# Two modulation rows that share the partitions in one set of TensorE products, and 48 warm-up transposes for 44

**Profiler page.** One profiled execution on the slowest core, in us unless ns is written; L12 is line 12 of the kernel. 1 busy time (PEld: TensorE's weight loads), 2 busy tenths in 40 slices (PEclk: granted clock), 3 DMA queues, 4 the chain that ended last, 5 costly groups with the idle time before them and its releaser, 6 DMA issues.

```text
span 312.3 us, 4235 instructions; the slowest of 8 cores (310.5 to 312.3 us)
## 1 busy us (share of the span) xinstructions
PE 303.3 (97%) x1450; PEld 255.3 (82%) x1450; DVE 223.6 (72%) x393; ACT 184.7 (59%) x351; POOL 129.0 (41%) x113
## 2 busy tenths in 40 slices
PE   7799999999999999999999999999999999999993
PEld 7788888888888888888878888888887999888882
DVE  2778897878888867968888867759777857333334
ACT  3168578668768585866486785855881446353210
POOL 1143844899564546546365645543510210000002
PEclk9799999999999999999999999999999999999999
DMA  6992982177552952466152451300410009500003
GB/s 178 305 318 50 284 211 91 56 227 147 183 184 71 306 174 84 147 225 201 36 194 76 165 167 38 134 1 2 146 56 0 2 6 286 215 0 3 0 2 136
DMA packets 12695, 39.90 MB, mean 128 GB/s; under 512 B 1792, under 2 KB 2048, under 8 KB 12160
## 3 DMA queue, kind: packets, MB, share of 16 engines
q1 hardware_dynamic: 12240, 39.21, 40.6%
q10 hardware_dynamic: 432, 0.40, 0.4%
HBM read 38.55 MB, written 1.05 MB: 127 GB/s over the span
## 4 chain that ended last, share of the span: by engine, by line
PE 94%; DMA 2%; issue 1%; DVE 1%; SPq 1%; POOL 0%; POOLq 0%
PE bank L1000 87%; DMA w_int<-wmod_cols 2%; PE bank L1016 2%; PE bank L1130 1%; PE bank L1078 1%; PE bank L1227 1%; PE bank L1139 1%; SPq L297 1%; PE bank L1110 1%; POOL res L435 0%; PE bank L1106 0%; PE bank L1081 0%; PE bank L1126 0%; POOLq L77 0%; DVE hF L980 0%
## 5 line engine op out<-in xcount | busy, mean ns | idle before, releaser
L1000 PE MATMUL bank<-hT_hl,w_hl 128*128 128x512 f32 (+1 forms) x676 | 153.4, 382 | 0.0
L1000 PEld LDWEIGHTS bank<-hT_hl,w_hl 128*128 128x128 f32 x676 | 123.3, 188 | 24.9 <-issue 0.6
L369 POOL TENSOR_TENSOR w_hl<-wqkv_raw,w_hl 128x512 fp32r<-128x512 f32 x48 | 61.8, 1301 | 33.9 <-ACT w_hl L456 29.6
L1000 PE MATMUL bank<-wo_hl,v_hl 128*128 128x512 f32 x208 | 50.0, 390 | 0.0
L487 ACT ACTIVATE bank<-bank,neg_max 128x512 f32<-128x512 f32 x62 | 40.7, 657 | 11.4 <-DVE neg_max L700 11.4
L1000 PE MATMUL bank<-k_hl,q_hl 128*128 128x512 f32 x192 | 46.1, 389 | 0.0
L1000 PEld LDWEIGHTS bank<-wo_hl,v_hl 128*128 128x128 f32 x208 | 38.9, 188 | 8.0
L700 DVE TENSOR_REDUCE neg_max<-bank 128x1 f32<-128x512 f32 x64 | 41.7, 686 | 0.8 <-PE bank L1000 0.6
L1000 PEld LDWEIGHTS bank<-k_hl,q_hl 128*128 128x128 f32 x192 | 36.0, 188 | 7.5
L390 POOL TENSOR_TENSOR wo_hl<-wo_raw,wo_hl 128x512 fp32r<-128x512 f32 x16 | 20.6, 1298 | 30.1 <-ACT wo_hl L470 30.1
L395 POOL TENSOR_TENSOR v_hl<-v_sum,v_hl 128x512 fp32r<-128x512 f32 x15 | 19.5, 1297 | 25.2 <-ACT v_hl L517 25.1
(11 more groups left out here) (136 smaller groups left out, 387.2 us busy)
## 6 DMA issues: line engine op xcount, KB each, us to landing
w_int<-wffn SPq DMA_DIRECT2D x15, 768.0 KB, 6.4
wqkv_raw<-wqkv SPq DMA_DIRECT2D x15, 512.0 KB, 5.8
wqkv_raw<-wqkv SPq DMA_DIRECT2D x18, 256.0 KB, 3.9
wo_raw<-wo SPq DMA_DIRECT2D x16, 256.0 KB, 3.6
hF<-wmod_rows SPq DMA_DIRECT2D x3, 1024.0 KB, 7.7
wqkv_raw<-wffn SPq DMA_DIRECT2D x3, 768.0 KB, 5.5
w_int<-wmod_cols SPq DMA_DIRECT2D x4, 512.0 KB, 9.3
res<-x SPq DMA_DIRECT2D x4, 256.0 KB, 4.5
```

The lines of the kernel that those rows point to most:

```text
L369: return pool.tensor_tensor(w_hl[:, h % 2, LO, cols], wqkv_raw[:, h % 2, a, :, :].rearrange("p k n -> p (k n)"), as_f32(w_hl[:, h % 2, HI, ...
L1000: ins = pe.matmul(out_, lhsT_hl(left), rhs_hl(right), start=start and n == 0, stop=stop and n == len(passes) - 1)
```

**Old kernel.**

| what | us |
|---|---|
| time, median of 3 runs (lowest to highest) | 314.64 (313.35 to 314.83) |
| the profiled execution's own time | 314.12 |
| its span on the slowest core (4); all cores | 312.3; 310.5 to 312.3 |
| TensorE matmuls busy on core 4 | 303.3 (97% of the span) |
| VectorE, ScalarE, GpSimd busy | 223.6, 184.7, 129.0 |
| load of the `cb` weights issued; VectorE's first read of them | 97.93; 107.72 |
| loads of modulation rows into `hF` and `w_int`, issue to landing, lowest and highest of four | 7.3; 13.8 |

**Computes.**

```python
mod = (silu(c) @ wmod).reshape(8, 6, 1, -1)          # 512 x 3072 weights
sa, ca, ga, sb, cb, gb = (mod[:, i] for i in range(6))
ga, gb = (sign(g) * maximum(abs(g), 0.25) for g in (ga, gb))
h = layernorm(x) * (1 + ca) + sa
x = x + ga * attention(h, w_qkv, w_o)                # 512 tokens, 16 heads of 128
h = layernorm(x) * (1 + cb) + sb
x = x + gb * (down(silu(gate(h)) * up(h)))           # weights given as integers with scales, hidden size 1408
```

**Patch.** The weights of `sb` and `cb` are loaded in two halves: `hF` holds in its lower 64 partitions a half of the rows of `sb`, and in its upper 64 the same half of `cb` (two transfers for each load). VectorE adds up both loads, eight blocks in all as before, in one `part`, by the columns of `c_pair`, which ScalarE copies from `silu(c)` at the start. One set of four products in unit 8 takes the place of the two sets in units 6 and 8; its right side is `halves`, two columns that select the lower and the upper partitions. One VectorE addition writes `mod2` in place of two. The number of warm-up transposes, a hardware loop over four, goes from 44 to 48.

```diff
 RSQRT_A, RSQRT_B = 0.703952253, 2.38924456
 HALLEY = 0.375 * RSQRT_A
-WARM_UP = 44
+WARM_UP = 48
...
-ROW_GA, ROW_SB, ROW_CB, ROW_GB = range(4)
+ROW_GA, PAIR_0, PAIR_1, ROW_GB = range(4)
+MOD_GA, MOD_SB, MOD_CB, MOD_GB = range(4)
...
-PART_UNIT = {ROW_GA: -1, ROW_SB: 5, ROW_CB: 7, ROW_GB: 9}
+PART_UNIT = {ROW_GA: -1, PAIR_0: 5, PAIR_1: 7, ROW_GB: 9}
 PART_OF = {u: r for r, u in PART_UNIT.items()}
+ROWS_DONE = (ROW_GA, PAIR_1, ROW_GB)
...
             def load_row(r):
-                sp.dma_start(row_in[r][:, :, :], wmod_rows[r, :, :, :]).then_inc(d_row[r], 16)
+                if r not in (PAIR_0, PAIR_1):
+                    sp.dma_start(row_in[r][:, :, :], wmod_rows[(MOD_GA, MOD_GB)[r > PAIR_1], :, :, :]).then_inc(d_row[r], 16)
+                    return
+                from_ = slice((r - PAIR_0) * F, (r - PAIR_0 + 1) * F)
+                sp.dma_start(row_in[r][0:F, :, :], wmod_rows[MOD_SB, from_, :, :]).then_inc(d_row[r], 16)
+                sp.dma_start(row_in[r][F:P, :, :], wmod_rows[MOD_CB, from_, :, :]).then_inc(d_row[r], 16)
...
             act.activation(cS[:, :], cT[:, :], ACT.Silu).then_inc(s_cs, 1)
             act.preload_act_table(ACT.Exp)
+            act.wait_ge(s_cs, 1)
+            for n in range(2):
+                for into in (slice(0, F), slice(F, P)):
+                    act.activation(c_pair[into, n, :], cS[n * F:(n + 1) * F, :], ACT.Copy).then_inc(s_cpair, 1)
...
             def row_part(r, blocks=range(KT)):
 
-                dve.wait_ge(d_row[r], 16)
-                if r:
-                    dve.wait_ge(s_row, r)
+                pair = r in (PAIR_0, PAIR_1)
+                by = (lambda j: c_pair[:, r - PAIR_0, j:j + 1]) if pair else (lambda j: cS[:, j:j + 1])
+                dve.wait_ge(d_row[r], 32 if pair else 16)
+                if pair:
+                    dve.wait_ge(s_cpair, 4)
+                if r in (PAIR_0, ROW_GB):
+                    dve.wait_ge(s_row, 1 if pair else 2)
                 total = part if r else ps[BANK_SUM][:, :]
-                if 0 in blocks:
-                    dve.tensor_scalar(total, row_in[r][:, 0, :], cS[:, 0:1], None, ALU.mult).then_inc(s_part, 1)
                 for j in blocks:
-                    if j == 0:
+                    if j == 0 and r != PAIR_1:
+                        dve.tensor_scalar(total, row_in[r][:, 0, :], by(0), None, ALU.mult).then_inc(s_part, 1)
                         continue
                     dve.wait_ge(s_part, KT * r + j)
-                    dve.scalar_tensor_tensor(total if j < KT - 1 else part, row_in[r][:, j, :], cS[:, j:j + 1], total,
+                    dve.scalar_tensor_tensor(total if j < KT - 1 else part, row_in[r][:, j, :], by(j), total,
                                              ALU.mult, ALU.add).then_inc(s_part, 1)
 
             def part_lo(n):
@@ -787,10 +804,11 @@
                 dve.tensor_tensor(part_hl[:, LO, :], part, as_f32(part_hl[:, HI, :]), ALU.subtract).then_inc(s_partlo, 1)
 
             def row_finish(r):
-                dve.wait_ge(s_row, r + 1)
-                if r in (ROW_SB, ROW_CB):
-                    kind = SHIFT if r == ROW_SB else SCALE1
-                    dve.tensor_scalar(mod2[:, kind, :], ps[BANK_SUM][:, 0:KT], float(kind == SCALE1), None, ALU.add).then_inc(s_rowdone, 1)
+                dve.wait_ge(s_row, ROWS_DONE.index(r) + 1)
+                if r == PAIR_1:
+                    dve.tensor_tensor(mod2[:, :, :].rearrange("p a k -> p k a"),
+                                      ps[BANK_SUM][:, 0:2 * KT].rearrange("p (k a) -> p k a", k=KT),
+                                      shift_scale0[:, :].unsqueeze(1).broadcast_to([P, KT, 2]), ALU.add).then_inc(s_rowdone, 1)
                     return
...
+            for n in range(2):
+                for kind in range(2):
+                    dve.memset(halves[n * F:(n + 1) * F, kind:kind + 1], float(n == kind)).then_inc(s_halves, 1)
             dve.wait_ge(s_const, 4)
...
-                if ends is not None:
+                if ends in ROWS_DONE:
...
             def query_sums(u):
 
                 pe.wait_ge(s_sumlo, u + 1)
-                if u - 1 in PART_OF:
+                if PART_OF.get(u - 1) in ROWS_DONE:
                     if PART_OF[u - 1] == ROW_GA:
                         pe.wait_ge(s_guard, 2)
                     else:
-                        pe.wait_ge(s_rowdone, PART_OF[u - 1] + 1)
+                        pe.wait_ge(s_rowdone, ROWS_DONE.index(PART_OF[u - 1]) + 1)
...
                     pe.wait_ge(s_part, KT * (r + 1))
+                    pe.wait_ge(s_halves, 4)
                     for k in range(KT):
-                        ins = pe.matmul(ps[BANK_SUM][:, k:k + 1], part[:, k * P:(k + 1) * P], ones[:, :], start=True, stop=True)
+                        ins = pe.matmul(ps[BANK_SUM][:, 2 * k:2 * k + 2], part[:, k * P:(k + 1) * P], halves[:, :], start=True, stop=True)
...
-                if u - 1 in PART_OF:
+                if PART_OF.get(u - 1) in ROWS_DONE:
                     modulation_row(u, PART_OF[u - 1])
```

More of the change, by code:

```diff
@@ L114, in adaln_block @@
         cS = sb("cS", [P, KT], f32)
+        c_pair = sb("c_pair", [P, 2, KT], f32)
+        halves = sb("halves", [P, 2], f32)
         mod1 = sb("mod1", [P, KT, 2], f32)
@@ L161, in adaln_block @@
         d_out = [sem(f"d_out{n}") for n in range(len(PIECES))]
-        s_const, s_ones, s_cs = sem("s_const"), sem("s_ones"), sem("s_cs")
+        s_const, s_ones, s_cs, s_cpair, s_halves = (sem("s_const"), sem("s_ones"), sem("s_cs"), sem("s_cpair"),
+                                                    sem("s_halves"))
         s_colpart, s_cols, s_mod1 = sem("s_colpart"), sem("s_cols"), sem("s_mod1")
@@ L311, in _ @@
                 load_wo(h)
-            load_row(ROW_SB)
+            load_row(PAIR_0)
             sp.dma_start(sg_col[:, :], scale_gate).then_inc(d_scale, 16)
@@ L320, in _ @@
                     load_wv(u + 3)
-                if u in PART_OF and ROW_SB <= PART_OF[u] < ROW_GB:
+                if u in PART_OF and PAIR_0 <= PART_OF[u] < ROW_GB:
                     sp.wait_ge(s_part, KT * (PART_OF[u] + 1))
```

**Outcome.** Change in run time: -0.52%.

| what | before | after |
|---|---|---|
| median of 10 runs each, us | 314.25 | 312.46 |
| ratio after to before, 95% interval | | 0.9948 (0.9929 to 0.9967) |
| the profiled execution's own time | 314.12 | 311.86 |
| span of the slowest core; all cores | 312.3; 310.5 to 312.3 | 310.1; 309.0 to 310.1 |

A forecast was written before the change was run, and what follows sets the result against it. The prediction took TensorE to bound the head loop: 314.64 us less 0.81 for the set and 0.9 for the start gives 312.9 us, between 311.6 and 314.6.

The forecast's parts named there:

- TensorE runs back to back in the head loop, so what leaves it counts in full: Head loop: TensorE runs products back to back and is the bound, so time taken away on it counts in full.
- The set is worth 0.81 us: Head loop: the four products on `part` that go, from 105.67 us to the next projection at 106.48, save 0.81 us.
- A second column costs nothing: Head loop: the remaining set of four products keeps its four weight blocks and gets a second column, which should cost nothing.
- A core that pauses long falls to half the clock, and that costs 1.3 us: Start: after pauses like core 4's 1.73 us, half clock for about 3 us; 1.3 us separates cores 4 and 5.
- Four more transposes leave 1.15 us of pause, so the fall goes; I count 0.9 us: Start: four transposes take 0.58 us of the pause, leaving 1.15; the fall likely goes, counted as 0.9 of 1.3 us.
- the start: Second term, on the warm-up pause before the first columns: a gain of 0.9 us, less sure than the first term.
- The second paired load may come late and hold VectorE: Load issued at 97.93 us, read at 107.72: if late, VectorE stalls and holds the next head's scores, about 315.8 us.

**Why the prediction was mostly right, and which step missed.**

The forecast was 312.9 us; measured were 312.46 us as the median and 0.9948 (0.9929 to 0.9967) of the kernel before. The main cause of the gain is the set of four products on `part`, one of the two that summed the rows `sb` and `cb` over the partitions, which went from TensorE: 0.95 us, in every profile. Of the first comparison's 1.6 us that leaves some 0.7 us, as much as the 0.6 us of its interval. Between the two profiled executions the slowest core gained another 0.8 us before the first head's sum over queries, at the start. The later runs did not give it back dependably: the whole change measured 0.9976 on one other chip and 0.9951 on another.

- **"TensorE runs back to back in the head loop, so what leaves it counts in full": right.** The unit (the pass of the loop over one head) that held the set went from 14.78 to 13.83 us, the length of its neighbours. From the first head's sum over queries to the last head's, the 24 profiled cores with both sets took 192.00 to 192.08 us and the 56 with one set 190.97 to 191.07 us. With the rows changed alone and 44 transposes kept, the kernel took 0.9971 of the kernel before on one chip and 0.9961 on another.
- **"The set is worth 0.81 us": the term was too small.** It was read from the start of the set to the start of the next group. The next group pays 0.15 us more (3.03 for 2.88 us of twelve matmuls), and the distance between two like events on either side of it gives 0.95 us. With the pause filled in both kernels by 60 transposes, the ratios are 0.9975 without the changed rows and 0.9943 with them, on two chips, 1.0 us apart.
- **"A second column costs nothing": right.** The remaining set has 0.95 us of matmuls and makes a unit of 14.78 us, with one column as with two.
- **"A core that pauses long falls to half the clock, and that costs 1.3 us": right in the mechanism, while the price varies.** In ten profiles with 80 cores, 16 fell before 16 us, and all 16 had paused 1.56 us or more between the warm-up and the first column; of the 61 that paused less none fell. Three cores paused 1.56, 1.56 and 2.67 us and did not fall, so in these profiles a long pause went before every fall but did not always bring it. By the number of warm-up transposes, 6 of 8 cores fell with 32, 7 of 24 with 44, 3 of 32 with 48 and none of 16 with 60. From the first column to the second head's sum, 15 of the 16 cores that fell took 40.1 to 40.4 us, and one, which fell for twice as long, 41.5 us; the others took 38.4 to 39.4 us. A fall thus costs about 0.8 to 1.7 us, least beside cores that waited for VectorE on the way (0.36 us on core 5 of the kernel before). Of the 1.3 us between cores 4 and 5 that the prediction took for the price, 0.9 us was the fall. With the warm-up cut to 32 transposes the kernel took 315.11 us.
- **"Four more transposes leave 1.15 us of pause, so the fall goes; I count 0.9 us": this step missed, in its size.** It took one core's pause in one execution for that of every core and run. The pause is the arrival of the weights (first column at 9.05 to 10.99 us on the cores that waited for them) less the end of the warm-up, which moves with the moment at which the pace of the transposes doubles (4.3 to 7.7 us in the kernel before). Both differ from core to core and from run to run, and the slowest of eight cores sets the time. So 48 transposes only make the fall rarer. Alone in the kernel before they gave 0.9991 (0.9979 to 1.0003); on one chip, the rows with 44 and with 48 gave 0.9961 and 0.9951, 0.3 us apart and not clear of the scatter. A smaller slip lies in the mean of 6.42/44 = 0.146 us for one transpose. That mixes two paces, 0.21 us and later 0.11 us, and the ones that are added run at the later pace: 0.44 us for four, not 0.58. On core 4 that would have left 1.29 us instead of 1.15, still less than any pause before a fall.
- **Why the sum was near all the same.** That is in part luck. The set was put 0.14 us too low, the start too high for the runs that changed the transposes alone (0.3 us), and the forecast set out from 314.64 us, the median of three runs, where ten gave 314.25. In the first comparison 0.9 us for the start was near the 0.7 us that was left for it: the profile of the kernel after had no fall on any core, and in five of its ten runs no core was over 310.3 us. In the later comparisons a core near 312 us was the usual case: the whole change measured 0.9976 in one, with falls behind pauses of 1.58 and 1.82 us. What makes the pauses shorter in one comparison than in another was not tried and stays open.
- **"The second paired load may come late and hold VectorE": it did not happen.** VectorE read the second load at 106.86 us, 9.3 us after its second half was issued at 97.58 us, with no idle time before it. Of the two halves on core 3, the first landed in 5.7 and 11.1 us and the second in 7.8 and 14.0 us; as VectorE did not wait, the 14.0 us must be the early load, and the later one came 1.5 us ahead of its read. The Trainium skill, DMA: Bandwidth & Descriptors, section Rules for kernel authors, says that two transfers to disjoint halves of the partitions serialize on the same engines. The trace fits that, without showing which engines they took: on three cores looked at, first halves landed 5.5 to 11.1 us after their issue and second halves, issued 0.5 us later, 7.5 to 14.0 us.

In the Trainium skill, TensorE: Matmul & The Clock Gate, section What's actually happening, the clock has two states, 1.2 and 2.4 GHz, activity releases the lower one, and the moment of the change varies from run to run. The trace agrees on all three: 0.50 and 1.00 are the levels seen around the falls, a transpose goes from 0.21 to 0.11 us within the warm-up, and it does so anywhere from 4.3 to 7.7 us. That range is wider than the 500 ns to either side that the page gives for the change.

**What to carry to other kernels.**

Price an instruction group in a full queue by the distance between two like events on either side of it, not by start to start: the neighbour can hold part of the cost, here 0.15 of 0.95 us. Price filler work by its pace at the place where it is added, and measure the pause that it must fill on every core and over several runs, since with eight cores the slowest one sets the time. Take a pace from the distance between starts, not from a count in a stretch, which holds also what reaches over its edges. Here 60 transposes took the fall away (0.9975 alone and 0.9943 with the rows) where four more were worth about 0.3 us, not clear of the scatter.

**What the runs showed of the hardware.**

- The granted clock was recorded as 1.00 from the first instruction on, while a transpose took 0.21 us at first and 0.11 us later. The pace of like instructions tells the first rise of the clock; that record does not.
- The pause and the fall that follows it stand at different places of the trace. On core 4 of the kernel before, the pause was 1.73 us and the first column began at 9.88 us; the granted clock was 1.00 up to 11 us, 0.75 from 11 to 12 us, 0.50 from 12 to 14 and 0.54 from 14 to 15. In 15 of 16 falls the clock fell like this, between 11.0 and 12.4 us, when dense work had started again; in one, with 32 transposes, it fell at 9.8 us, within a pause of 2.71 us.
- The whole change against the kernel before measured 0.9948, 0.9976 and 0.9951 in three comparisons, with intervals of 0.1 to 0.2% to either side. The last two were made on different chips; whether the chip or the occasion makes the difference is not shown. A gain that hangs on how the slowest core starts needs more than one comparison.
